# Attention units in another order: the first half of the batch complete at item 39 instead of 47, for one more weight load

### Which function is being tuned?

```python
# x: 8 batches x 128 tokens x 512 channels, float32
h = x @ W.T + b + 2 * (x @ A[slot]) @ B[slot]        # conditioned input, an adapter per batch
q, k, v = rope(h @ Wq), rope(h @ Wk), h @ Wv         # 32 query heads, 8 groups of 4
x = x + concat(softmax(causal(q @ k.T / sqrt(128))) @ v) @ Wo + bo
h2 = polynomial_of_degree_7(x, coeffs)               # elementwise
p = softmax([h2, mean|h2| text / mean|h2| vision] @ gate_w + gate_b)
x = x + top-2 of three experts act_e(h2 @ w1[e] + b1[e]) @ w2[e] + b2[e], chosen per batch
```

### Which lines change?

The list of units is put in another sequence: the pairs 0 to 3 of the first half now all stand among the first five units, and the second halves of pairs 2 and 1 come last. The pair of unit 3 is no longer that of unit 2, so there are six loads of a pair where there were five. The last item of batch b of the first half is 36 + b where it was 44 + b, and the steps at which the first four batches are prepared and turned move by eight to earlier ones. Nothing of the second half's preparation, the expert weights or the experts moves.

```diff
-ORDER = [(0, 0), (0, 1), (1, 0), (1, 1), (2, 0), (3, 0), (3, 1), (2, 1)]
+ORDER = [(0, 0), (0, 1), (1, 0), (2, 0), (3, 0), (3, 1), (2, 1), (1, 1)]
...
 def final_item(b):
-    return 44 + b if b < HB else 56 + b
+    return 36 + b if b < HB else 56 + b
 
 
 def prep_at(b):
-    return (48, 51, 54, 57, 64, 65, 66, 67)[b]
+    return (40, 43, 46, 49, 64, 65, 66, 67)[b]
...
 def turned_in(n):
-    return {52: [0], 55: [1], 58: [2], 61: [3], 66: [4], 67: [5], 68: [6]}.get(n, [])
+    return {44: [0], 47: [1], 50: [2], 53: [3], 66: [4], 67: [5], 68: [6]}.get(n, [])
```

### What did one profiled run look like?

How to read it: one execution, slowest core, us unless ns; L and a number is a source line. 1 busy time by engine, 2 the same in 40 slices (tenths; PEclk the granted TensorE clock), 3 DMA queues, 4 the chain that set the end, 5 groups by cost and what they waited for, 6 DMA issues and landing times.

```text
span 796.9 us, 11466 instructions
## 1 busy us (share of the span) xinstructions
PE 759.6 (95%) x3865; PEld 638.1 (80%) x3865; DVE 435.3 (55%) x735; ACT 413.9 (52%) x1064; POOL 503.7 (63%) x401
## 2 busy tenths in 40 slices
PE   5899999999999999999999999999989975989998
PEld 4688888888888888888888888888867754768886
DVE  3734545544555455444554555666875754877334
ACT  4446665565555655665655566566757523432110
POOL 4579879576566767777965676677877742752220
PEclk9999999999999999999999999999999977999999
DMA  7514001120101111121221002110123210100001
GB/s 206 176 49 170 13 27 54 53 54 14 27 27 39 55 40 41 56 78 53 80 54 27 28 27 76 31 54 14 54 64 108 70 64 0 53 1 27 27 0 53
DMA packets 45354, 42.77 MB, mean 54 GB/s; under 512 B 3874, under 2 KB 33074, under 8 KB 45298
## 3 DMA queue, kind: packets, MB, share of 16 engines
q1 hardware_dynamic: 44578, 41.19, 17.4%
q10 hardware_dynamic: 432, 0.59, 0.3%
q0 software_dynamic: 288, 0.27, 0.1%
HBM read 39.94 MB, written 2.10 MB: 53 GB/s over the span
## 4 chain that ended last, share of the span: by engine, by line
PE 78%; DVE 10%; ACT 5%; issue 4%; SPq 2%; DMA 1%; ACTq 0%; DVEq 0%
PE psum L998 23%; PE psum L1000 22%; PE psum L999 22%; PE psum L1120 6%; PE psum L1107 3%; ACT probs L575 2%; DVE pT_lo L824 1%; DVE neg_max L837 1%; DVE oT_lo L821 1%; DVE probs L832 1%; DVE even L703 1%; ACT even L509 1%; DVE even L706 1%; DVE router L741 1%; ACT square L503 1%
## 5 line engine op out<-in xcount | busy, mean ns | idle before, releaser
L998 PE MATMUL psum<-hT_hi,W_hi 128*128 128x512 f32 x416 | 169.9, 409 | 10.6 <-ACT a_f L543 10.6
L909 POOL TENSOR_TENSOR W_lo<-raw,W_hi 128x512 fp32r<-128x512 f32 x120 | 158.8, 1342 | 24.0 <-ACT W_hi L462 23.9
L575 ACT ACTIVATE probs<-probs,neg_max 128x128 f32<-128x128 f32 x256 | 99.8, 391 | 135.0 <-DVE neg_max L837 135.0
L970 POOL TENSOR_TENSOR probs<-probs,row_inv 128x512 f32<-128x512 f32 x64 | 69.5, 1086 | 151.2 <-DVE row_inv L693 151.2
L1000 PE MATMUL psum<-hT_hi,W_lo 128*128 128x512 f32 x416 | 164.3, 395 | 0.0
L999 PE MATMUL psum<-hT_lo,W_hi 128*128 128x512 f32 x416 | 164.0, 394 | 0.0
L939 POOL TENSOR_TENSOR rot_s<-rot_s,tables 128x512 f32<-128x512 f32 x80 | 106.5, 1332 | 5.8 <-ACT rot_s L491 5.6
L818 DVE TENSOR_TENSOR acc<-psum,acc 128x512 f32<-128x512 f32 x64 | 44.2, 690 | 117.5 <-PE psum L1000 117.2
L998 PE MATMUL psum<-W_hi,oT_hi 128*128 128x512 f32 x256 | 102.4, 400 | 6.0 <-DVE oT_lo L821 6.0
L999 PE MATMUL psum<-W_lo,oT_hi 128*128 128x512 f32 x256 | 101.6, 397 | 0.0
L1000 PE MATMUL psum<-W_hi,oT_lo 128*128 128x512 f32 x256 | 101.1, 395 | 0.0
(11 more groups left out here) (162 smaller groups left out, 1439.2 us busy)
## 6 DMA issues: line engine op xcount, KB each, us to landing
raw<-in_L_attn_Wq SPq DMA_DIRECT2D x40, 256.0 KB, 2.8
raw<-in_L_attn_Wo SPq DMA_DIRECT2D x40, 256.0 KB, 2.7
raw<-in_L_ffn_w SPq DMA_DIRECT2D x24, 256.0 KB, 2.6
raw<-in_L_attn_Wk SPq DMA_DIRECT2D x10, 256.0 KB, 2.9
raw<-in_L_attn_Wv SPq DMA_DIRECT2D x10, 256.0 KB, 2.9
acc<-in_x SPq DMA_DIRECT2D x4, 512.0 KB, 5.8
out<-acc SPq DMA_DIRECT2D x8, 256.0 KB, 2.0
x_early<-x_T SPq DMA_DIRECT2D x4, 256.0 KB, 5.9
```

The source lines that it names most:

```text
L575: ins = act.activation(probs[q][:, r * P:(r + 1) * P], probs[q][:, r * P:(r + 1) * P], ACT.Exp, bias=neg_max[:, col:col + 1], accum_out=ro ...
L909: pool.tensor_tensor(packed_view(lo, kind), split_view(raw_of(i), kind), packed_view(hi.bitcast(F32), kind), ALU.subtract).then_inc(s_lo, 1)
L970: pool.tensor_tensor(v, v, row_inv[:, q * REP:(q + 1) * REP].unsqueeze(2).to_broadcast([P, REP, P]), ALU.mult).then_inc(s_probs, 1)
L998: pe.matmul(to, s_h, m_h, start=first and i == 0, stop=False)
```

### How fast was the old version?

| what | before |
|---|---|
| median of three runs | 796.29 us |
| profiled execution, its own time | 798.59 us |
| its span on the core | 796.9 us |
| mean granted clock of TensorE | 0.983 |
| busy: TensorE matmul, VectorE, ScalarE, GpSimd | 759.6, 435.3, 413.9, 503.7 us |
| bytes by DMA | 42.77 MB |

### What did the forecast say?

TensorE was taken to bound the attention until the last steps, where waits for VectorE count. A gain of 5.5 us, less some 0.4 for transposes, plus a few tenths, gave 790.7 us, range 788.0 to 794.5.

### Faster or slower?

New time over old: 0.9966, so close to no change.

The changed kernel takes 793.68 us (median of 19 runs, 791.74 to 795.48) against 796.37 us for the kernel before on the same chips (19 runs, 793.97 to 798.27): a ratio of 0.9966, 95% interval 0.9957 to 0.9975, or 2.7 us less. The profiled execution took 793.8 us, its span is 792.1 us.

What follows compares the result with a forecast made beforehand.

Steps and rivals of the forecast that it cites:

- the preparation lay on the path of the late steps: Last attention steps: VectorE's polynomial for the last first-half batch delays oT_lo, for instance by 1.68 us; moving it gains 5.5 us.
- The three late steps: Last attention steps, without the preparation: each about the cheapest seen, 5.63 us; 16.9 us in place of 22.4.
- a few tenths: Late steps: extra gain of a few tenths of a us, since even the cheapest step held part of the polynomial.
- The added load of 20 weight chunks: GpSimd, 20 chunks at 1.342 us: 26.8 us more work in slices at 5 to 7 tenths, counted as costing nothing.
- The way named for the other side: Items 46 to 54, two loads meeting the preparation: late weights hold TensorE 9 us, time about 800 us; slower 0.05.
- 0.4 us for the transposes that move: TensorE's transposes of the prepared batch: they move to earlier steps and don't vanish, taking some 0.4 us off the gain.
- what follows shifts with these steps: After the late steps: the second half's preparation and the experts start from them and should shift with them.

### Why the prediction had the direction right and the size wrong

A step carries one item of the attention further; TensorE's transposes of each item's probabilities mark the steps. oT_hi and oT_lo are the high and low parts of an item's attention output, cast by ScalarE and formed by VectorE, and TensorE's output projection waits for them.

The main cause of the outcome: the change takes the last first-half batch's preparation, above all its polynomial, out of three late steps (items 57 to 60) in which TensorE has no projections to hide a wait behind, and they fall from 22.39 to 17.83 us; but 1.70 us come back in the fifteen steps before them, and 2.7 us remain. With the new order kept and the preparation put back at its old steps, the three steps took 22.37 us and the kernel was 0.2% slower than before, so the move of the preparation is the whole gain.

- **That the preparation lay on the path of the late steps and that its removal pays** was right. Before, in one of these steps, VectorE did 2.1 us of polynomial between one item's exponentials and the next item's oT_lo, and the exponentials came 7.22 and then 7.10 us apart.
- **The three late steps were forecast at 5.63 us each, the cheapest of the three seen, 16.9 us in all for 22.4, and "a few tenths" less.** This step failed: they took 17.83 us. 5.63 us was one interval of TensorE just after a long one of 9.65 us, TensorE catching up with its queue; the loop that drove it ran at over 7 us, to be read on ScalarE's exponentials. Once the polynomial was gone the next loop set the pace, ScalarE's exponentials, three weight casts, oT_hi and VectorE's four operations: 6.36 us in each of the last two of the three steps. 1.54 us of that are the weight casts, which stand ahead of oT_hi in ScalarE's queue. With these casts done one place later, where ScalarE waits anyway, the three steps took 15.32 us, TensorE's own 5.1 us each. So the late stretch gave 4.56 us where 5.5 and a few tenths were counted; with the casts out of the way as well it gave 7.07.
- **The added load of 20 weight chunks was counted at nothing.** This step failed too: it cost 1.24 us. The forecast went by GpSimd's tenths, but the load that now runs beside the preparation also lengthens ScalarE's queue, and oT_hi stands in it. Without the load of unit 6 (pair 2 for the second half, whose chunks come at the preparation's steps) the fifteen steps took 134.45 us for 135.69. About 0.4 us were lost in a step where oT_hi came right behind three weight casts, about 0.8 us after two casts had waited 1.54 us for late chunks; how much of this would stay with the chunks in time is open. In steps with two loads but no preparation, added casts were free: by item 42 ScalarE had cast 73 chunks instead of 61, and items 0 to 42 take 372.7 us before and after.
- **The way named for the other side, late weights that hold TensorE for 9 us,** happens only in small and by a detour: late chunks hold ScalarE's casts, and TensorE waits 0.49 us, for oT_lo and not for weights.
- **0.4 us for the transposes that move** was right: 0.46 us. That what follows shifts with these steps was right too: items 60 to 63 take 24.46 and 24.43 us.

Summed: -4.56 us from the late steps, +0.46 for the moved transposes, +1.24 for the load, -2.86 us. The forecast had -5.5, +0.4 and some -0.5, the few tenths because "even that step held a part of the polynomial", together 5.6 us of gain; it should have asked what else stood in the loop.

Why the profile before did not show the 1.24 us in advance: TensorE is drawn as busy nearly throughout. From 450 to 586 us it is busy 135.62 of 136 us before and 135.27 after, a difference of 0.35 us where 1.24 were lost. The Trainium skill's page "Perfetto Trace Analysis", section "Identifying the Most-Contended Engine", says that TensorE's matmul busy share is not a good measure of how close a kernel is to its roofline, because pipelined matmuls look smaller in the trace. The trace agrees that busy time misleads, here on a small loss, by those numbers; the distance between the markers of the steps is what told.

### What carries over to other kernels?

When work is taken out of a loop of engines, price the loop that comes next before you price the gain: write down, in queue order, all that stands between one item's operation and the same operation of the next item, on each engine, and read the period on the engine that drives it, not on the one that follows. A busy share below nine tenths did not make added work free here (GpSimd's and ScalarE's tenths left room, and 1.24 us were lost); what counts on an engine that works through a queue is whether the work stands ahead of something that another engine waits for.

### What did the runs show of the hardware?

A queue's order alone was worth 2.5 us here: with equal work, three casts ahead of oT_hi gave three steps of 17.83 us, behind pT_hi 15.32 us. The Trainium skill's page "PSUM — Partial Sum Buffer", section "Engine vs sequencer instructions", says that the queues of ScalarE and VectorE are strictly first in, first out. The trace agrees: oT_hi starts at 591.76 us, right behind the casts, although the last matmul of its operand had started at 590.08.

The granted clock differs too, but the gain does not come from it. TensorE's timeline of the kernel before, behind 3.03 us of idle time that end at 588.72 us:

```profile
589.20 0.63 PE L999 MATMUL psum<-W_lo,oT_hi 128*128 128x512 f32 x1
589.63 0.63 PE L1000 MATMUL psum<-W_hi,oT_lo 128*128 128x512 f32 x1
...
592.69 0.39 PE L999 MATMUL psum<-W_lo,oT_hi 128*128 128x512 f32 x1
592.92 0.40 PE L1000 MATMUL psum<-W_hi,oT_lo 128*128 128x512 f32 x1
```

The stretch from 580 to 600 us, before and then after (stretch, busy us and count of TensorE, its weight loads, VectorE, ScalarE and GpSimd, granted clock, DMA share, GB/s):

```profile
580.00:600.00 20.00, 16.37 (x82) 13.54 (x81) 14.30 (x24) 12.74 (x41) 13.05 (x11) 0.91 0.31 83
```

```profile
580.00:600.00 20.00, 17.30 (x98) 14.60 (x97) 9.83 (x20) 13.34 (x41) 13.88 (x12) 1.00 0.25 79
```

Behind that gap matmuls follow each other every 0.43 us, the lower level of 1.2 GHz, and from 592.5 us on every 0.23; the stretch is granted 0.91. After the change the gaps are 1.32 and 1.31 us, and it is granted 1.00. Eight intervals at the lower level cost TensorE about 1.5 us (estimated from the intervals at either level), but they set no step: TensorE waited for oT_lo again right after, 0.59 us at 595.94 us, and the chain of waits of the kernel before holds VectorE and ScalarE alone from 584 to 602 us.
